# Six attention and feed-forward layers on eight cores: norms seeded on ScalarE, merged rotary products, unrolled programs and earlier bank waits

### Which function is being tuned?

```python
xn = layernorm(x)
s = causal_attention(xn, qkv_w) @ out_w.T + out_b      # one head of 128, scale 1/sqrt(128)
y = xn
for i in range(6):                                     # 16 heads of 64, windows of 32
    q, k, v = split(shift_tokens(y) @ Wqkv[i], 3)
    q, k = l2norm(q) * qs[i], l2norm(k) * ks[i]
    q = q*cos*scale + rotate_half(q)*sin*scale
    k = k*cos/scale + rotate_half(k)*sin/scale
    a = softmax(8 * q @ k[this window and the one before].T, masked) @ v
    y = a @ Wo[i] + y
    z = layernorm(shift_tokens(y)) * g[i] + bln[i]
    h, gate = split(z @ W1[i] + b1[i], 2)              # 341 each
    y = (h * gelu(gate)) @ W2[i] + b2[i] + y
return x + s * silu(y)
```

### What was edited?

The code does this:

- Norms: ScalarE makes `exp(-0.5 * ln(v))` and its square in three small activations; VectorE keeps the clamp and two operations of a Newton step (`CHAIN` 9 to 3). The tables of ScalarE are loaded by name (`preload_act_table_set`), two loads a step as before.
- Rotary products: the product with cosines and that with sines are one VectorE operation of 128x1024 outputs into `t12`; the swap of halves moves from VectorE's read to GpSimd's read in `join` (the host rolls the sine table).
- Each engine's program is written in three parts: the first steps one by one, a loop over the middle steps, and the last steps one by one. The order of calls, the order of jobs and the bank of each job are new. In the first steps VectorE makes two of the low weight splits.
- TensorE: a call can be given waits (`then`) that it makes ahead of its last matmuls; the call behind it is then `held` and does not wait for its bank. Waits that an earlier call has already made are left out. The open matmuls of the scores no longer wait for q and k; the scores calls wait for a half each.

```diff
-CHAIN = 9
+CHAIN = 3
@@ banks
-BANK = {"Q": (0, 2,), "K": (0, 1,), "PT": (0, 2,), "V": (1, 3,), ... "OUT": (2,), "U": (0, 3,), "MEAN": (1,), "VAR": (2,), ... "ATTN": (1,)}
+BANK = {"Q": (2, 3,), "K": (1, 3,), "PT": (0, 3,), "V": (1, 1,), ... "OUT": (2,), "U": (0, 3,), "MEAN": (0,), "VAR": (0,), ... "ATTN": (0,)}
@@ ScalarE
+            def roots(n, i):
+                if i == 0:
+                    act.wait_ge(norms_made.sem, norms_made.of(n, 1))
+                    nc.scalar.activation(norm_l[:], norm_v[:], ACT.Ln).then_inc(roots_made.sem, 1)
+                    return
+                act.wait_ge(roots_made.sem, roots_made.of(n, i))
+                if i == 1:
+                    nc.scalar.activation(norm_y[:], norm_l[:], ACT.Exp, scale=-0.5).then_inc(roots_made.sem, 1)
+                else:
+                    nc.scalar.activation(norm_a[:], norm_y[:], ACT.Square).then_inc(roots_made.sem, 1)
@@ GpSimd, join
-                v = t1[:, n % 2, g, :]
-                nc.gpsimd.tensor_tensor(v, v, t2[:, g, :], ALU.add).then_inc(joined.sem, 1)
+                v = t1[:, n % 2, g, :].rearrange("p (h s d) -> p h s d", h=H, s=2)
+                turned = t2[:, g, :].rearrange("p (h s d) -> p h s d", h=H, s=2)[:, :, ::-1, :]
+                nc.gpsimd.tensor_tensor(v, v, turned, ALU.add).then_inc(joined.sem, 1)
@@ VectorE, rope
-                nc.vector.tensor_tensor(t1[:, n % 2, g, h:h + 512]..., bank[:]..., tab[:, 0]..., ALU.mult)
-                turned_product(nc.vector, n, g, h, bank[:]).then_inc(roped.sem, 1)
+                nc.vector.tensor_tensor(t12[:, n % 2:3:2 - n % 2, g, h:h + 512].rearrange("p k (h d) -> p k h d", h=heads),
+                                        bank[:].rearrange("p (h d) -> p h d", h=heads).unsqueeze(1).to_broadcast(both),
+                                        rot[:, n // NT % 2, :, n % NT, g, :].unsqueeze(2).to_broadcast(both),
+                                        ALU.mult).then_inc(roped.sem, 1)
@@ TensorE
-            def job(kind, n, j=0):
+            def job(kind, n, j=0, seen=None, held=False):
                 key = (kind, n, j)
-                if key in BEFORE:
+                if not held and key in BEFORE and released(BEFORE[key]) != seen:
                     pe.wait_ge(*released(BEFORE[key]))
                 return bank_of(key)
+            def ahead(waits, left=1):
+                if len(waits) >= left and waits[-left]:
+                    pe.wait_ge(*waits[-left])
+            def bank_free(kind, n, j=0):
+                key = (kind, n, j)
+                return released(BEFORE[key]) if key in BEFORE else None
@@ project (as an example of then)
                 mm(to, xs_hi[:, n % NT], hi, True, False)
+                ahead(then, 2)
                 mm(to, xs_hi[:, n % NT], lo, False, False)
+                ahead(then)
                 mm(to, xs_lo[:, n % NT], hi, False, True).then_inc(projected.sem, 1)
@@ scores_open, scores
-                pe.wait_ge(q_ready.sem, q_ready.of(n, 2))
-                pe.wait_ge(k_ready.sem, k_ready.of(n, 2))
...
+                if i % 2 == 0 and not keys_held:
+                    pe.wait_ge(*keys_made(n, i // 2))
+                if i % 2 == 0 and not queries_held:
+                    pe.wait_ge(*queries_made(n, i // 2))
@@ TensorE's program: the middle part
+            for s in range(5, 21):
+                scores(s - 1, 1, then=(bank_free("PT", s - 2, 0),))
+                transpose_p(s - 2, 0, then=(bank_free("SPREAD", s - 3), bank_free("PT", s - 2, 1)), held=True)
+                spread(s - 3, held=True)
+                transpose_p(s - 2, 1, then=(queries_made(s - 1, 1),), held=True)
+                scores(s - 1, 2, queries_held=True)
+                scores(s - 1, 3, then=(bank_free("GATE", s - 3),))
+                hidden(s - 3, "GATE", then=(bank_free("VALUE", s - 3),), held=True)
+                hidden(s - 3, "VALUE", held=True)
+                values(s - 2, 0)
+                values(s - 2, 1)
+                values_in(s - 1, 0)
+                values(s - 2, 2)
+                values(s - 2, 3)
+                ffn_out(s - 3)
+                scores_open(s)
+                attend(s - 2, 0)
+                attend(s - 2, 1)
+                project(s + 1, 0)
+                project(s + 1, 1)
+                values_in(s - 1, 1, then=(bank_free("Q", s, 0),))
+                transpose_qk(s, 0, 0, then=(bank_free("Q", s, 1),), held=True)
+                mean(s - 2)
+                transpose_qk(s, 0, 1, held=True)
+                project(s + 1, 2, then=(bank_free("K", s, 0),))
+                transpose_qk(s, 1, 0, then=(bank_free("K", s, 1),), held=True)
+                transpose_qk(s, 1, 1, held=True)
+                project(s + 1, 3, then=(bank_free("VAR", s - 2), queries_made(s, 0)))
+                variance(s - 2, held=True)
+                scores(s, 0, queries_held=True)
```

More of the change, by code:

```diff
@@ L740, in _ @@
+            queries(3, 0)
+            queries(3, 1)
+            square(4, 2)
+            centred_squares(1)
+            keys(3, 0)
+            keys(3, 1)
+            square(4, 3)
+            probabilities_out(2, 0)
+            gelu_tables(2)
+            probabilities_out(2, 1)
+            gelu(1, 0)
+            gelu(1, 1)
+            gelu(1, 2)
+            for s in range(5, 21):
+                exp_tables(s - 1)
                 values_copy(s - 2, 0)
@@ new lines, in _ @@
+                    first_weights_low(0, 1)
+            scale_input(0)
+            rope(0, 0)
+            first_weights_low(0, 2)
+            rope(0, 1)
+            rope(0, 2)
+            input_low(1)
+            rope(0, 3)
+            sums_of_squares(0)
+            norms(0, 0)
+            rope(1, 0)
+            norms(0, 1)
+            norms(0, 2)
+            rope(1, 1)
+            rope(1, 2)
+            sums_of_squares(1)
+            norms(1, 0)
+            rope(1, 3)
+            norms(1, 1)
@@ new lines, in _ @@
+            norms(1, 2)
+            input_low(2)
+            input_low(3)
+            maxima(0)
+            subtract(0)
+            rope(2, 0)
+            sums(0)
+            reciprocals(0)
+            rope(2, 1)
+            rope(2, 2)
+            rope(2, 3)
+            sums_of_squares(2)
+            norms(2, 0)
+            maxima(1)
+            rope(3, 0)
+            norms(2, 1)
+            norms(2, 2)
+            subtract(1)
+            rope(3, 1)
+            sums(1)
+            residual(0)
@@ new lines, in _ @@
+            reciprocals(1)
+            centre(0)
+            for s in range(3, 19):
+                rope(s, 2)
+                variances(s - 3)
+                rope(s, 3)
+                standardise(s - 3)
+                affine(s - 3)
+                sums_of_squares(s)
+                gated_values(s - 3, 0)
+                gated_values(s - 3, 1)
+                gated_values(s - 3, 2)
+                maxima(s - 1)
+                subtract(s - 1)
+                norms(s, 0)
+                layer_output(s - 3)
+                norms(s, 1)
+                input_low(s + 1)
+                norms(s, 2)
+                sums(s - 1)
+                residual(s - 2)
+                rope(s + 1, 0)
+                reciprocals(s - 1)
+                centre(s - 2)
+                rope(s + 1, 1)
@@ new lines, in _ @@
+            rope(19, 2)
+            variances(16)
+            rope(19, 3)
+            standardise(16)
+            affine(16)
+            sums_of_squares(19)
+            gated_values(16, 0)
+            gated_values(16, 1)
+            maxima(18)
+            gated_values(16, 2)
+            subtract(18)
+            norms(19, 0)
+            layer_output(16)
+            norms(19, 1)
+            norms(19, 2)
+            input_low(20)
+            sums(18)
+            residual(17)
+            rope(20, 0)
@@ new lines, in _ @@
+            centre(17)
+            reciprocals(18)
+            rope(20, 1)
+            variances(17)
+            rope(20, 2)
+            standardise(17)
+            affine(17)
+            rope(20, 3)
+            maxima(19)
+            gated_values(17, 0)
+            gated_values(17, 1)
+            gated_values(17, 2)
+            subtract(19)
+            sums_of_squares(20)
+            norms(20, 0)
+            layer_output(17)
+            norms(20, 1)
+            norms(20, 2)
+            input_low(21)
@@ new lines, in _ @@
+            sums(19)
+            residual(18)
+            rope(21, 0)
+            reciprocals(19)
+            centre(18)
+            rope(21, 1)
+            variances(18)
+            rope(21, 2)
+            standardise(18)
+            affine(18)
+            sums_of_squares(21)
+            rope(21, 3)
+            norms(21, 0)
+            gated_values(18, 0)
+            gated_values(18, 1)
+            maxima(20)
+            gated_values(18, 2)
+            subtract(20)
+            norms(21, 1)
@@ new lines, in _ @@
+            norms(21, 2)
```

(149 more changed lines are left out.)

954 lines of the change are left out of this document (719 added, 235 removed), and 15 rows, old and new, of the table JOBS.

### Where does the old version spend its time?

One profiled execution on the slowest core, in us unless ns is written; L12 is line 12 of the kernel. 1 busy time (PEld: TensorE's weight loads), 2 busy tenths in 40 slices (PEclk: granted clock), 3 DMA queues, 4 the chain that ended last, 5 costly groups with the idle time before them and its releaser, 6 DMA issues.

```text
span 483.3 us, 19864 instructions; the slowest of 8 cores (472.0 to 483.3 us)
## 1 busy us (share of the span) xinstructions
PE 432.0 (89%) x8206; PEld 358.7 (74%) x8230; DVE 388.1 (80%) x859; ACT 338.6 (70%) x607; POOL 321.9 (67%) x204
## 2 busy tenths in 40 slices
PE   5365899989989979999999999999999999999982
PEld 4244688878878868888877878878888878887762
DVE  3578788988988975889898898998998989894434
ACT  2343578778787764877877878787787867867654
POOL 3777687695695792866886797696787759544100
PEclk9997999999999995999999999999999999999998
DMA  7734142234133342242262143134223212311200
GB/s 116 166 74 102 35 112 80 68 112 128 31 101 88 82 87 58 57 123 67 58 133 74 47 117 100 55 104 112 68 58 102 61 38 73 79 32 41 68 1 22
DMA packets 32328, 37.84 MB, mean 78 GB/s; under 512 B 5232, under 2 KB 23024, under 8 KB 32240
## 3 DMA queue, kind: packets, MB, share of 16 engines
q1 hardware_dynamic: 32240, 36.58, 30.2%
HBM read 18.21 MB, written 0.26 MB: 38 GB/s over the span
## 4 chain that ended last, share of the span: by engine, by line
PE 80%; issue 7%; ACT 5%; DVE 4%; DMA 2%; POOL 2%; SPq 1%; ACTq 0%; DVEq 0%; POOLq 0%
PE ring L1082 43%; PE pj L1082 14%; PE sc L1082 9%; PE ring L1115 8%; PE ring L1154 5%; DMA qsc_sb<-qsc_dram 2%; PE ring L1225 1%; DVE norm_v L827 1%; ACT sq L575 1%; ACT kT L580 1%; ACT qT L580 1%; SPq L340 1%; DVE t L325 1%; POOL t L496 0%; POOL t L505 0%
## 5 line engine op out<-in xcount | busy, mean ns | idle before, releaser
L505 POOL TENSOR_TENSOR t<-t,norm_r 128x1024 f32<-128x1024 f32 x48 | 90.4, 1905 | 102.0 <-DVE norm_r L798 102.0
L496 POOL TENSOR_TENSOR t<-t 128x1024 f32<-128x1024 f32 x48 | 112.6, 2365 | 3.9 <-DVE t L325 3.9
L815 DVE TENSOR_TENSOR t<-pj,rot 128x512 f32<-128x512 f32 x96 | 66.1, 689 | 23.3 <-ACT sq L575 17.6
L575 ACT ACTIVATE sq<-pj 128x512 f32<-128x512 f32 x96 | 57.4, 598 | 33.8 <-PE pj L1082 33.3
L1082 PEld LDWEIGHTS ring<-pT,v 64*64 64x64 f32 x2304 | 53.3, 137 | 18.3 <-issue 16.1
L325 DVE TENSOR_TENSOR t<-pj,rot 128x512 f32<-128x512 f32 x96 | 65.4, 681 | 0.0
L1082 PE MATMUL ring<-pT,v 64*64 64x32 f32 x2304 | 61.6, 225 | 2.8 <-issue 2.7
L1082 PE MATMUL pj<-w_hi,xs_hi 128*128 128x512 f32 x96 | 47.0, 489 | 17.8 <-DVE xs_lo L955 13.2
L827 DVE TENSOR_REDUCE norm_v<-sq 128x32 f32<-128x2048 f32 x24 | 54.6, 2276 | 0.0
L515 POOL TENSOR_TENSOR pn<-e,den 128x1024 f32<-128x1024 f32 x24 | 45.7, 1904 | 12.2 <-DVE den L891 12.2
L1082 PE MATMUL ring<-pT,v_sb 64*64 64x32 f32 x768 | 51.8, 222 | 0.0
(11 more groups left out here) (119 smaller groups left out, 952.6 us busy)
## 6 DMA issues: line engine op xcount, KB each, us to landing
v<-v_sb SPq DMA_DIRECT2D x96, 128.0 KB, 2.3
wst<-wqkv_dram SPq DMA_DIRECT2D x66, 128.0 KB, 2.5
v<-v_sb SPq DMA_DIRECT2D x84, 64.0 KB, 2.0
wo_sb<-wo_dram SPq DMA_DIRECT2D x24, 128.0 KB, 2.4
wf_sb<-wf_dram SPq DMA_DIRECT2D x18, 134.5 KB, 2.3
wf_sb<-wf_dram SPq DMA_DIRECT2D x6, 134.0 KB, 2.5
qsc_sb<-qsc_dram SPq DMA_DIRECT2D x6, 128.0 KB, 5.1
v<-wqkv_dram SPq DMA_DIRECT2D x6, 128.0 KB, 5.4
```

What stands on the lines that cost most here:

```text
L496: nc.gpsimd.tensor_tensor(v, v, t2[:, g, :], ALU.add).then_inc(joined.sem, 1)
L505: nc.gpsimd.tensor_tensor(v, v, norm_r[:, n % NORMS, g * H:g * H + H].unsqueeze(2).to_broadcast([P, H, D]), ALU.mult).then_inc(normed.sem, 1)
L575: nc.scalar.activation(sq[:, c // 2, h:h + 512], pj[c % 2][:], ACT.Square).then_inc(squared.sem, 1)
L815: nc.vector.tensor_tensor(t1[:, n % 2, g, h:h + 512].rearrange("p (h d) -> p h d", h=heads), bank[:].rearrange("p (h d) -> p h d", h=heads ...
```

### How long did it take before?

| what | before |
|---|---|
| time, median of 2 runs | 487.09 us (485.49 to 488.68) |
| profiled execution: its time | 485.09 us |
| profiled execution: span of the slowest core | 483.3 us |
| spans of the 8 cores | 472.0 to 483.3 us |
| mean granted TensorE clock of the cores | 0.975 to 0.988 |
| busy, TensorE matmul / weight load | 432.0 us (89%) / 358.7 us (74%) |
| busy, VectorE / ScalarE / GpSimd | 388.1 (80%) / 338.6 (70%) / 321.9 us (67%) |
| TensorE busy, 60 to 120 us / 240 to 300 / 360 to 420 | 57.42 / 57.96 / 58.27 us of 60 |
| TensorE busy in 180 to 190 us, granted clock there | 10.00 us of 10, 0.50 |
| idle of GpSimd ahead of its scaling of q and k, for `norm_r` | 102.0 us |
| ScalarE table loads, 120 to 420 us | 2 x 17, 1.283 us each |

### What happened to the run time?

Run time went down by 7.4%.

The kernel became faster by 7.4%: ratio to before 0.9258, 95% interval 0.9179 to 0.9337. The profiled execution took 449.33 us (before 485.09 us). The plain median of the runs after is 463.71 us (before 487.24 us beside them), since in most of them one die or both ran at a lower granted clock; the ratio leaves disturbed runs of both kernels out. The forecast was 467 us with a range of 453 to 481, a ratio of 0.96: the right direction, but too small a gain.

The account below looks back on a forecast made before the run. TensorE was taken to bound the kernel where the change acts. Boundary, key-copy, start and drain gains summed to 487 less 16 to 32 us, not all kept by the slowest core because of its clock: 467 us, range 453 to 481.

Parts of the forecast that it names:

- VectorE's savings are off TensorE's path: Norms and rotary products on VectorE: less work only keeps buffers and norms from becoming late; no time in the sum.
- 0.11 us at a call's boundary, 3 to 7 boundaries a step recovered, 7 to 18 us: TensorE calls beginning behind waits: second matmul after 0.34 us, next after 0.23; recovers 0.3 to 0.8 us a step.
- 16 of its 23 steps (8 to 16 us): Middle steps: their share of the boundary gain, 7 to 18 us, and key-copy gain, about 5 us, over 23 steps.
- At the start 3 to 5 us, in the drain 1 to 4 us: Both ends: VectorE low splits and earlier weight copies give 3 to 5 us; the drain's own order 1 to 4.
- 4 to 7 us for the seven steps: Steps outside the middle: their share of the 12 to 23 us forecast for 23 steps.
- the clock only as a risk: Slowest core: its granted clock fell to half for 10 us once and may again, so not all gain is kept.
- The stall of 0.29 us for the key copy: Mask matmul on TensorE, nearly every step: wait split by halves and moved to the scores, about 5 us gained.
- Merged rotary products: VectorE: two operations of 0.69 us become one like the 1.21 us operation, 0.16 us saved four times a step.
- The warned-of slowdown: Bank wait delaying a call's completion, plus VectorE-ScalarE-VectorE hop in norms: half a microsecond more per step, about 498 us.

### Why the forecast had the direction right and the gain too small

The main cause of the measured outcome is a pair: the new order of calls, and the nine-operation norm chain taken off VectorE. The new order removes most of the waits that held TensorE in the kernel before, and what holds it then is the norm chain, which the change takes away at the same time. With order, banks and written-out ends alone, the kernel had a ratio of 0.9693 (some 15 us gained). With the new arithmetic alone in the old order it had 0.9934 (3 us). Order and arithmetic together, with every wait at its call's start, had 0.931 (34 us), and the whole change has 0.9258 (36 us): some 15 us of gain are in the combination. Of the arithmetic it is the norm chain: putting that chain alone back into the new kernel gave 0.9644, which is 18 to 19 us slower.

Point by point:

- **"VectorE's savings are off TensorE's path": this is the step that made the gain too small.** The forecast judged it by the old profile, in which TensorE was idle for 14 us of 360 in the middle, and gave the norm chain and the rotary products nothing in the sum. It did say that they keep norms and buffers from becoming late when TensorE quickens, and that is what they do, but it put no time to it. For the old order that nothing was nearly right (3 us). With the chain put back into the new kernel, TensorE waited for VectorE for 9.2 us between 24 and 90 us, against 2.8 us without it (core 5). In the middle its weight loads waited 5.2 us in 240 us for the q and k that GpSimd scales with the norms, and no such wait shows without the chain. The middle, 16 of the 24 steps, was 6.2 us longer with the chain. In the old order TensorE waited elsewhere: 12.3 us at the start for VectorE's low half of the input, 6.1 us in the middle for VectorE's input of the layer norm, and the short chain left both (11.8 and 6.4 us). There is little room for VectorE in the new order: one more reduction of 1.22 us on it per step, placed behind the norms, slowed the new kernel's middle by 0.96 us a step, to 280.3 us, and TensorE waited for the rotary product in its projection bank (10.1 us in 240 us).
- **"0.11 us at a call's boundary, 3 to 7 boundaries a step recovered, 7 to 18 us": the row was misread, and this step failed too.** The 0.34 us between two matmuls belongs to a projection that follows a matmul of another kind. One that follows another projection takes 0.23 us, in the kernel before as well, though it begins a call behind waits of its own. Taking all waits ahead back to the start of their calls cost 2.5 us in all by the ratios (0.931 against 0.9258, intervals overlap), 0.17 us a step in the middle. Putting back the waits that an earlier wait covers cost 0.04 us a step. Both together are a quarter of the 0.84 us a step that the middle gained. New order and banks gave 0.34 us a step (278.5 to 273.1 us), and the arithmetic about 0.3 us (272.4 to 267.7 us with the waits at their calls). What the forecast gave to 16 of its 23 steps (8 to 16 us) holds the measured 13.5 us by luck.
- **Where the middle's time went** shows in the idle time of TensorE's weight loads, 120 to 360 us on core 5: 26.6 us in the kernel before, 20.1 us with the order alone, 16.9 us with the chain alone put back, 12.6 us after. The 16 middle steps took 278.5, 272.4, 271.2 and 265.0 us.
- **"At the start 3 to 5 us, in the drain 1 to 4 us": both mis-sized.** VectorE sums the squares of q and k once in each of the 24 steps; the start, up to its fifth sum, gained 11.0 us and everything behind the 21st gained 11.6 us, and the forecast's 4 to 7 us for the seven steps in them do not close the gap. At the start the order alone gained only 2 us (87.7 to 85.7); the rest needed the short norm chain (84.5 us with the chain put back, 76.7 without). There the chain is not only 1.2 us a step: its small operations also stall behind GpSimd's, by 7.9 us against 4.4 us with the short chain (core 6). TensorE had less to do, and the clock granted to it in 36 to 48 us was 0.72 to 0.86 on average on all eight cores, before and with the chain put back, partly at the lower of its two levels (1.2 GHz), where the new kernel had 1.00 (2.4 GHz) on all eight. On core 5, at 0.72 with the chain put back, TensorE had been busy for 9.0 us in the 12 us ahead and 9.4 us without the chain, and in the stretch of the fall for 8.6 against 11.1 us. The forecast counted the clock only as a risk; part of the gain at the start may be clock that was not lost. How large a part is open: with the extra reduction the clock was 0.70 to 0.86 in 24 to 36 us on seven cores (three in the new kernel), and the start lost only 2.0 us. In the last stretch it is the order of the written-out drain that gained: 58.7 us before, 50.7 us with the order alone.
- **The stall of 0.29 us for the key copy** went, as forecast, but it was read on the slowest core. In 120 to 360 us two of the eight cores of the kernel before had it (14 times each, 4.1 and 4.2 us), the other six had no such wait over 0.15 us. How much of the order's 5.4 us in the middle it is was not tried apart.
- **Merged rotary products: the durations were right** (1.22 us measured, 1.21 estimated), and the gain in the end is about 1 us or nothing (ratio 0.9671 with them and the chain undone, 0.9644 with the chain alone undone, within the intervals).
- **The warned-of slowdown**, a bank wait that holds back the call ahead of it and a longer hop to ScalarE, did not show: with all bank waits back at their calls the kernel was not faster, and GpSimd's idle time for the norms fell from 102.0 to 61.3 us.

The extra reduction had the chain's length and the chain's total cost, but took 2.0 us at the start and 15.3 us in the middle, against the chain's 7.8 and 6.2 us. So where an operation stands decides what it costs: in the middle the reduction makes the rotary product late, for which TensorE waits at once, and the chain makes the norms late, which reach TensorE only through GpSimd. At the start 6.4 of the chain's 7.8 us are longer waits of TensorE for VectorE (9.2 against 2.8 us on core 5). How these divide between more VectorE work, the stalls behind GpSimd (3.5 us more) and the lost clock was not tried, nor other places for the chain.

### What carries over to other kernels?

An engine off the path of the old schedule can be on that of the new one. VectorE was busy for 215.2 of 240 us in the middle of the kernel before and for 224.2 us with the new order and the old arithmetic (core 5). Price such an engine's relief together with the new schedule: here the two parts were worth 34 us together and 15 and 3 us apart. Before a gap is put down to a wait, compare it with places that have the same waits and another neighbour. Cut a pipelined kernel's time by stage before summing; here over six tenths of the gain lay in the start and behind the 21st step, which the steady-state rows say nothing about. When an experiment that should be neutral comes out slower in one stretch only, look there for what the edit itself added: here the old kernel with the new arithmetic was 0.8% slower until six table loads of ScalarE in its last steps, 1.28 us each and five of them in a row, were taken out, and 0.7% faster without them.

### What did the runs show of the hardware?

- A small VectorE operation on SBUF operands can last as long as what GpSimd is doing: with the nine-operation chain put back into the new kernel, the same operation on 128x32 elements took 1.74 us at 53.3 us and 0.18 us at 73.4 us; up to 2.35 us was seen (370.6 us), beside a GpSimd operation of 2.35 us. In each such case, there and in the new kernel, both ended within 0.15 us of each other (cores 5 and 6). The Trainium skill's page "SBUF — State Buffer", section "SBUF: two separate sides", says that VectorE and GpSimd hold a shared pair of ports under an exclusive lock for a whole instruction, VectorE when it has two SBUF inputs or runs in a two-port mode. The trace agrees: the operations with such long instances are the small norm ones and the low split of the input, all from SBUF; no reduction and no operation that reads PSUM stands among them.
- A wait whose signal has long come is cheap here: putting such waits back at TensorE's calls for the values and the attention's output, and at some calls of ScalarE and VectorE, cost 0.04 us a step. What shows in the timeline is the neighbour: the second matmul of a projection starts 0.23 us after the first behind another projection and 0.30 to 0.34 us behind a matmul of another kind, in the kernel before, after, and with all these waits put back. Why is open.
- Six table loads of ScalarE in a row took 7.7 us with no work between them (463.89 to 471.62 us, in the old order with the new arithmetic): a load that nothing uses isn't skipped. The next activation started 0.01 us after the last load.
